# Indirect DMA calls, an attention load, the order of the steps and the split of the last block in a one-core transformer layer kernel

**Profile.** How to read it: one execution, slowest core, us unless ns; L and a number is a source line. 1 busy time by engine, 2 the same in 40 slices (tenths; PEclk the granted TensorE clock), 3 DMA queues, 4 the chain that set the end, 5 groups by cost and what they waited for, 6 DMA issues and landing times. The chain is left out here.

```text
span 1541.3 us, 27202 instructions
## 1 busy us (share of the span) xinstructions
PE 1337.8 (87%) x8496; PEld 599.7 (39%) x8497; DVE 552.9 (36%) x1704; ACT 1146.9 (74%) x1419; POOL 196.3 (13%) x239
## 2 busy tenths in 40 slices
PE   7759999999999999999999999999867786785681
PEld 4523333333333333333333333333344565653441
DVE  5703323133232332322323122112235565643644
ACT  4449999999999999999899999999734344432431
POOL 1000000000000000000000000000014433324264
PEclk9979999999999999999999999999879788998795
DMA  7675556655665556655565446439532244555533
GB/s 186 227 164 137 117 135 156 132 136 116 148 159 116 136 124 153 158 102 136 146 144 147 102 107 135 100 82 245 112 101 82 89 132 139 175 156 159 165 118 102
DMA packets 139538, 210.96 MB, mean 137 GB/s; under 512 B 56336, under 2 KB 102288, under 8 KB 130960
## 3 DMA queue, kind: packets, MB, share of 16 engines
q1 hardware_dynamic: 133328, 193.38, 50.9%
q0 software_dynamic: 6144, 16.79, 3.4%
HBM read 147.19 MB, written 67.11 MB: 139 GB/s over the span
## 5 line engine op out<-in xcount | busy, mean ns | idle before, releaser
L705 ACT ACTIVATE work<-ps 128x1024 f32<-128x1024 f32 x1024 | 951.5, 1084 | 71.7 <-DVE ps L541 37.8
L636 PE MATMUL ps<-work 128*32 128x512 f32 x4096 | 549.0, 608 | 0.0
L628 PE MATMUL ps<-Q_st,K_st 64*128 64x512 f32 (+3 forms) x2432 | 441.9, 430 | 44.3 <-ACT work L705 28.2
L628 PEld LDWEIGHTS ps<-Q_st,K_st 64*128 64x128 f32 x2432 | 231.5, 185 | 543.8 <-ACT work L705 452.8
L541 DVE TENSOR_TENSOR ps<-ps,small 128x128 f32<-128x128 f32 x512 | 153.5, 300 | 744.3 <-PE ps L628 742.7
L505 POOL COPY work<-V_all 128x256 f32 (+1 forms) x32 | 12.9, 403 | 924.5 <-PE ps L636 924.4
L636 PEld LDWEIGHTS ps<-work 128*32 128x32 f32 x4096 | 81.0, 108 | 114.3 <-issue 88.2
L2051 POOL DMA_INDIRECT xs_dram<-part,decay x64 | 67.1, 1049 | 81.4 <-DMA xs_dram<-part,decay 53.5
L2065 POOL DMA_INDIRECT xT<-y_dram,decay x64 | 67.0, 1047 | 78.7 <-DMA xT<-y_dram,decay 38.0
L2204 PE MATMUL ps<-ident,work 128*128 128x128 f32 x192 | 35.0, 312 | 27.8 <-DVE work L2278 13.3
L2222 PE MATMUL ps<-stack,work 128*128 x384 | 58.4, 302 | 0.4 <-DVE work L2283 0.3
(11 more groups left out here) (181 smaller groups left out, 1058.3 us busy)
## 6 DMA issues: line engine op xcount, KB each, us to landing
K_st<-halves_dram SPq DMA_DIRECT2D x256, 256.0 KB, 5.7
halves_dram<-work SPq DMA_DIRECT2D x64, 512.0 KB, 3.7
Q_st<-halves_dram SPq DMA_DIRECT2D x256, 128.0 KB, 5.6
work<-xs_dram SPq DMA_DIRECT2D x96, 128.0 KB
y_dram<-work SPq DMA_DIRECT2D x48, 256.0 KB
work<-in_L_attn_x SPq DMA_DIRECT2D x16, 512.0 KB, 4.9
attn_dram<-work SPq DMA_DIRECT2D x16, 256.0 KB, 6.7
work<-attn_dram SPq DMA_DIRECT2D x8, 512.0 KB
```

Of the source, the lines that this page charges most:

```text
L628: m = nc.tensor.matmul(ps[:, half_of(s, half) + c % 2, q0 % CH:q0 % CH + w], K_st[tile, par, a, s * P:(s + 1) * P], Q_st[tile, par, a, at: ...
L636: m = nc.tensor.matmul(ps[STRIP * c:STRIP * (c + 1), ACC + par], Vg[:, par, s], probs[:, probs_of(par, s), chunk(c)], start=s == 0, stop=s ...
L705: nc.scalar.activation(probs[:, probs_of(par, s), half * HALF:(half + 1) * HALF], src, ACT.Exp, scale=SCALE).then_inc(s_["exp_done"], 1)
```

**Starting point.**

| what | before |
|---|---|
| median of 3 runs | 1541.01 us (1538.05 to 1542.67) |
| the profiled execution's own time | 1543.51 us |
| its span in the trace | 1541.3 us |
| mean granted TensorE clock | 0.941 of full speed |
| busy: TensorE / ScalarE / VectorE / GpSimd | 87% / 74% / 36% / 13% |
| scatters, L2051 on GpSimd | 64 calls, 67.1 us busy, 1049 ns each; 81.4 us idle just before them, 53.5 of it ended by an earlier scatter's transfer |
| gathers, L2065 on GpSimd | 64 calls, 67.0 us busy, 1047 ns each; 78.7 us idle just before them, 38.0 of it ended by an earlier gather's transfer |
| busy in 1355 to 1475 us: TensorE / VectorE / ScalarE / GpSimd | 78.0 / 52.7 / 42.5 / 37.2 us of 120 |
| busy in 1475 to 1541 us: TensorE / VectorE / ScalarE / GpSimd | 32.6 / 30.5 / 14.7 / 40.0 us of 66 |

**Task.**

```python
def _layernorm(x, axis=-1, eps=1e-05):
    m = jnp.mean(x, axis=axis, keepdims=True)
    v = jnp.var(x, axis=axis, keepdims=True)
    return (x - m) / jnp.sqrt(v + eps)
...
    def _L0_ffn_ref(x, router_w, wg_r, wu_r, wd_r, wg_s, wu_s, wd_s):
...
        gs = jnp.einsum('td,ndm->tnm', flat, wg_s)
        us = jnp.einsum('td,ndm->tnm', flat, wu_s)
        out = jnp.einsum('tnm,nmd->td', jax.nn.silu(gs) * us, wd_s)
        logits = (flat @ router_w).astype(jnp.float32)
        probs = jax.nn.softmax(logits, axis=-1)
        weights, indices = jax.lax.top_k(probs, TOP_K)
        weights = weights / (weights.sum(axis=-1, keepdims=True) + 1e-09)
...
        g = jnp.einsum('td,edm->tem', flat, wg_r)
        u = jnp.einsum('td,edm->tem', flat, wu_r)
        h = jax.nn.silu(g) * u
        h = h * comb[:, :, None]
        out = out + jnp.einsum('tem,emd->td', h, wd_r)
        return out.reshape(orig_shape)
    x = L0_attn_x
    x = x + _layernorm(_L0_attn_ref(_layernorm(x, axis=-1), ...), axis=-1)
    x = x + _layernorm(_L0_ffn_ref(_layernorm(x, axis=-1), ...), axis=-1)
    return x
```

**Modification.**

- A scatter or gather call (gathers of the first half only) waited in pairs: every second call waited for the one just before it. Now each waits for the call two back, counted by semaphores of its own for each of the two choices.
- SC (r-1, 2) goes ahead of S1 (r+1), SC (r-1, 3) behind it, so two calls stand between the two factors' computations of a block and not four.
- The steps of blocks 3 and 4 are reordered.
- The attention and input loads of block 1 are issued ahead of the attention's last iterations' final weight load, not behind it.
- In the second half's expert loop the gathers of a block start every five slots instead of every four, the sums of the four blocks start at slots 7, 12, 17 and 22 instead of 6, 10, 14 and 18, and what follows the sums shifts with them.
- The last block is summed, normalised and stored as two parts of two tiles.

```diff
--- before.py
+++ after.py
@@ -490,10 +490,10 @@
 
                         wait(sp, "sc_ps", n * NHALF)
                         first_block["weights"](sp, 0)
+                        first_block["next_block"](sp)
             pairs(sp, pair)
             wait(sp, "sc_ps", B * H * NHALF)
             first_block["weights"](sp, 1)
-            first_block["next_block"](sp)
             store_att(NPAIR - 1)
 
         @block.gpsimd
@@ -1499,13 +1499,14 @@
         "ve1", "rs1", "ve2", "rs2", "sh2", "x1_sb", "x1_kept", "xn_sb", "lsub_sb", "ex_sb", "both_sb"))
     yn_sb, idx_sb, bn3_sb = sem("f_yn_sb"), sem("f_idx_sb"), sem("f_bn3_sb")
     put_sb, get_sb, tab_sb = sem("f_put_sb"), sem("f_get_sb"), sem("f_tab_sb")
-    put_done = [sem(f"put_done{i}") for i in range(2)]
+    put_done = [[sem(f"put_done{par}{i}") for i in range(2)] for par in range(2)]
     sg_ps, su_ps, silu_sb, hid_sb, sd_ps, zs_sb = (sem("f_" + n) for n in ("sg_ps", "su_ps", "silu_sb", "hid_sb", "sd_ps", "zs_sb"))
     xs_in = [sem(f"xs_in{i}") for i in range(3)]
     tr_ps, tr_sb, gu_ps, gate_sb, wb_sb, hr_sb, hT_ps, hT_sb, dn_ps, y_done = (sem("f_" + n) for n in (
         "tr_ps", "tr_sb", "gu_ps", "gate_sb", "wb_sb", "hr_sb", "hT_ps", "hT_sb", "dn_ps", "y_done"))
     y_out = [sem(f"y_out{i}") for i in range(2)]
-    yg_in = [sem(f"yg_in{i}") for i in range(2)]
+    yg_in = [[sem(f"yg_in{par}{i}") for i in range(2)] for par in range(2)]
+    yg_last = [sem(f"yg_last{i}") for i in range(2)]
     first_sb, sum_sb, ve3, rs3, sh3, zn_sb, res_sb = (sem("f_" + n) for n in ("first_sb", "sum_sb", "ve3", "rs3", "sh3", "zn_sb", "res_sb"))
     out_done = [sem(f"out_done{i}") for i in range(2)]
 
@@ -1521,6 +1522,9 @@
     tiles_at = lambda n: slice(n * CT, (n + 1) * CT)
     x1_of = lambda r: x1b if r == 0 else x1[:, tiles_at(r), :]
 
+    PARTS = [(n, 0, CT) for n in range(NB - 1)] + [(NB - 1, 0, CT // 2), (NB - 1, CT // 2, CT // 2)]
+    tiles_of_part = lambda q: [PARTS[q][0] * CT + PARTS[q][1] + j for j in range(PARTS[q][2])]
+
 
 
 
@@ -1530,51 +1534,51 @@
 
     NP = NT // 2
     ORDER = [("T1", 1), ("LA", 2), ("EX", 0), ("KX", 0), ("Y", 1), ("TP", 0, 0), ("TP", 0, 1), ("RK", 0), ("U", 0, 0), ("PL", 0), ("CA", 0),
-             ("S1", 1), ("U", 0, 1), ("N1", 1, 0), ("N1", 1, 1), ("LX", 2), ("H", 0, 0), ("S2", 1), ("H", 0, 1), ("N2", 1), ("SC", 0, 0), ("SC", 0, 1)]
+             ("S1", 1), ("SC", 0, 0), ("U", 0, 1), ("N1", 1, 0), ("N1", 1, 1), ("LX", 2), ("H", 0, 0), ("S2", 1), ("H", 0, 1), ("N2", 1), ("SC", 0, 1)]
     for r in (1, 2):
-        ORDER += [("T1", r + 1), ("LA", r + 2), ("D", r - 1, 0), ("Y", r + 1), ("Z", r - 1, 0), ("T2", r), ("D", r - 1, 1), ("S1", r + 1),
-                  ("SC", r - 1, 2), ("SC", r - 1, 3), ("LG", r), ("Z", r - 1, 1), ("N1", r + 1, 0), ("N1", r + 1, 1), ("LX", r + 2), ("U", r, 0), ("EX", r), ("U", r, 1), ("S2", r + 1),
+        ORDER += [("T1", r + 1), ("LA", r + 2), ("D", r - 1, 0), ("Y", r + 1), ("Z", r - 1, 0), ("T2", r), ("D", r - 1, 1), ("SC", r - 1, 2), ("S1", r + 1),
+                  ("SC", r - 1, 3), ("LG", r), ("Z", r - 1, 1), ("N1", r + 1, 0), ("N1", r + 1, 1), ("LX", r + 2), ("U", r, 0), ("EX", r), ("U", r, 1), ("S2", r + 1),
                   ("TP", r, 0), ("TP", r, 1), ("H", r, 0), ("RK", r), ("H", r, 1), ("N2", r + 1), ("PL", r), ("CA", r), ("SC", r, 0), ("SC", r, 1)]
-    ORDER += [("SC", 2, 2), ("SC", 2, 3), ("T2", 3), ("T1", 4), ("LA", 5), ("LG", 3), ("D", 2, 0), ("EX", 3), ("Z", 2, 0), ("Y", 4), ("D", 2, 1), ("TP", 3, 0), ("TP", 3, 1),
-              ("RK", 3), ("Z", 2, 1), ("S1", 4), ("PL", 3), ("SC", 3, 0), ("N1", 4, 0), ("N1", 4, 1), ("LX", 5), ("SC", 3, 1)]
-    ORDER += [("T1", 5), ("LA", 6), ("S2", 4), ("U", 3, 0), ("TB", 0, 0), ("Y", 5), ("N2", 4), ("SC", 3, 2), ("H", 3, 0), ("T2", 4), ("U", 3, 1), ("S1", 5),
-              ("TB", 0, 1), ("TB", 0, 2), ("LG", 4), ("N1", 5, 0), ("N1", 5, 1), ("LX", 6), ("SC", 3, 3), ("H", 3, 1), ("TB", 0, 3), ("EX", 4), ("D", 3, 0), ("S2", 5),
-              ("Z", 3, 0), ("FE", 0), ("D", 3, 1), ("TP", 4, 0), ("TP", 4, 1), ("Z", 3, 1), ("RK", 4), ("N2", 5), ("PL", 4), ("CA", 4), ("SC", 4, 0), ("SC", 4, 1)]
+    ORDER += [("D", 2, 0), ("SC", 2, 2), ("T2", 3), ("Z", 2, 0), ("T1", 4), ("LA", 5), ("LG", 3), ("Y", 4), ("EX", 3), ("D", 2, 1), ("S1", 4), ("SC", 2, 3), ("Z", 2, 1),
+              ("TP", 3, 0), ("TP", 3, 1), ("N1", 4, 0), ("U", 3, 0), ("RK", 3), ("N1", 4, 1), ("LX", 5), ("PL", 3), ("S2", 4), ("SC", 3, 0), ("N2", 4)]
+    ORDER += [("T1", 5), ("LA", 6), ("TB", 0, 0), ("TB", 0, 1), ("T2", 4), ("SC", 3, 1), ("H", 3, 0), ("Y", 5), ("LG", 4), ("SC", 3, 2), ("S1", 5), ("SC", 3, 3), ("U", 3, 1),
+              ("TB", 0, 2), ("TB", 0, 3), ("EX", 4), ("N1", 5, 0), ("N1", 5, 1), ("LX", 6), ("H", 3, 1), ("FE", 0), ("TP", 4, 0), ("D", 3, 0), ("Z", 3, 0), ("D", 3, 1),
+              ("S2", 5), ("TP", 4, 1), ("Z", 3, 1), ("RK", 4), ("N2", 5), ("PL", 4), ("CA", 4), ("SC", 4, 0), ("SC", 4, 1)]
     for r, i in ((5, -1), (6, 5)):
         ORDER += [("T1", r + 1), ("LA", r + 2), ("P", 0, i), ("T2", r), ("FR", 0, 2 * r - 10), ("P", 0, i + 1), ("LG", r), ("Y", r + 1), ("EX", r), ("FR", 0, 2 * r - 9),
-                  ("P", 0, i + 2), ("S1", r + 1), ("SC", r - 1, 2), ("SC", r - 1, 3), ("P", 0, i + 3), ("TP", r, 0), ("N1", r + 1, 0), ("P", 0, i + 4),
-                  ("TP", r, 1), ("RK", r), ("N1", r + 1, 1), ("LX", r + 2), ("P", 0, i + 5), ("PL", r), ("S2", r + 1), ("CA", r), ("N2", r + 1), ("SC", r, 0), ("SC", r, 1)]
-    ORDER += [("SC", 6, 2), ("SC", 6, 3), ("T2", 7), ("P", 0, 11), ("LG", 7), ("P", 0, 12), ("EX", 7), ("P", 0, 13), ("TP", 7, 0), ("P", 0, 14), ("TP", 7, 1), ("RK", 7), ("P", 0, 15), ("PL", 7)]
+                  ("P", 0, i + 2), ("SC", r - 1, 2), ("S1", r + 1), ("SC", r - 1, 3), ("P", 0, i + 3), ("TP", r, 0), ("N1", r + 1, 0), ("P", 0, i + 4),
+                  ("N1", r + 1, 1), ("LX", r + 2), ("TP", r, 1), ("RK", r), ("S2", r + 1), ("P", 0, i + 5), ("PL", r), ("CA", r), ("N2", r + 1), ("SC", r, 0), ("SC", r, 1)]
+    ORDER += [("SC", 6, 2), ("SC", 6, 3), ("P", 0, 11), ("T2", 7), ("P", 0, 12), ("LG", 7), ("EX", 7), ("P", 0, 13), ("TP", 7, 0), ("P", 0, 14), ("TP", 7, 1), ("RK", 7), ("P", 0, 15), ("PL", 7)]
     ORDER += [("SC", 7, j) for j in range(CT)]
     ORDER += [("P", 0, 16), ("TB", 1, 0), ("P", 0, 17), ("TB", 1, 1), ("P", 0, 18), ("TB", 1, 2), ("P", 0, 19), ("TB", 1, 3), ("P", 0, 20), ("FR", 1, 0), ("P", 0, 21),
               ("FR", 1, 1), ("P", 0, 22), ("FR", 1, 2), ("P", 0, 23), ("FE", 1), ("FR", 1, 3), ("U", 4, 0), ("P", 0, 24), ("H", 4, 0), ("P", 0, 25), ("U", 4, 1)]
 
-    behind = {i: [] for i in range(-1, NP + 2)}
+    behind = {i: [] for i in range(-1, NP + 12)}
     behind[-1] += [("H", 4, 1)]
     behind[0] += [("D", 4, 0), ("Z", 4, 0)]
     behind[1] += [("D", 4, 1), ("Z", 4, 1)]
-    behind[NP + 2] = []
-    for n, i in enumerate((6, 10, 14, 18)):
+    for n, i in enumerate((7, 12, 17, 22)):
         for j in range(CT):
-            behind[4 * n + j - 1].append(("GA", n, j))
+            behind[5 * n + j - 1].append(("GA", n, j))
         for k in range(4):
             behind[i + k].append(("SM", n, k))
         behind[i + 4] += [("ST", n, 0)]
         behind[i + 5] += [("ST", n, 1), ("F3", n)]
-        behind[i + 6].append(("N3", n, 0))
-        behind[i + 7].append(("N3", n, 1))
-        behind[i + 8].append(("AD", n))
+        behind[i + 7].append(("N3", n, 0))
+        behind[i + 8].append(("N3", n, 1))
+        behind[i + 9].append(("AD", n))
     for i in range(-1, NP + 2):
         ORDER += [("P", 1, i)] + behind[i]
     gathers = lambda n: [("GA", n, j) for j in range(CT)]
-    sums = lambda n: [("SM", n, k) for k in range(4)]
-    stats = lambda n: [("ST", n, 0), ("ST", n, 1)]
-    norm = lambda n: [("N3", n, 0), ("N3", n, 1)]
-    ORDER += gathers(4) + gathers(5) + [("U", 5, 0), ("H", 5, 0)] + behind[NP + 2] + [("U", 5, 1), ("H", 5, 1), ("U", 6, 0), ("D", 5, 0), ("D", 5, 1), ("Z", 5, 0), ("Z", 5, 1), ("U", 6, 1)]
+    sums = lambda q: [("SM", q, k) for k in range(4)]
+    stats = lambda q: [("ST", q, 0), ("ST", q, 1)]
+    norm = lambda q: [("N3", q, 0), ("N3", q, 1)]
+    last = behind[NP + 2] + behind[NP + 3]
+    ORDER += gathers(4) + [("U", 5, 0)] + last + [("H", 5, 0), ("U", 5, 1)] + gathers(5) + norm(3) + [("H", 5, 1), ("U", 6, 0), ("AD", 3), ("D", 5, 0), ("D", 5, 1), ("Z", 5, 0), ("Z", 5, 1), ("U", 6, 1)]
     ORDER += sums(4) + [("H", 6, 0)] + stats(4) + [("F3", 4)] + gathers(6) + [("U", 7, 0), ("H", 6, 1), ("D", 6, 0)] + norm(4) + [("D", 6, 1), ("Z", 6, 0), ("Z", 6, 1), ("U", 7, 1)]
     ORDER += sums(5) + [("H", 7, 0), ("AD", 4)] + stats(5) + [("F3", 5)] + gathers(7) + [("H", 7, 1), ("D", 7, 0), ("D", 7, 1)] + norm(5) + [("Z", 7, 0), ("Z", 7, 1)]
     ORDER += sums(6) + [("AD", 5)] + stats(6) + [("F3", 6)] + norm(6)
-    ORDER += sums(7) + stats(7) + [("F3", 7), ("AD", 6)] + norm(7) + [("AD", 7)]
```

(111 more changed lines are left out.)

**Outcome.** Change in run time: -2.4%.

| what | before | after |
|---|---|---|
| median | 1540.51 us (1538.05 to 1542.67, 4 runs) | 1504.24 us (1496.34 to 1505.85, 4 runs) |
| ratio, 95% interval | | 0.9755 [0.9717, 0.9793] |
| the same pair on another chip | 1544.69 us (7 runs) | 1503.12 us (4 runs), 0.9733 [0.9708, 0.9759] |
| the profiled execution's own time, its span | 1543.51, 1541.3 us | 1502.86, 1500.7 us |
| block 1's second norm begins | 1144.22 us | 1140.29 us |

The last four rows are stages marked by instructions that both kernels have, taken from the timelines of ScalarE and GpSimd. They add up to the two spans: 3.9 + 15.6 + 21.9 - 0.8 = 40.6 us less.

The account below looks back on a forecast made before the run. No engine is full behind the attention; waiting in fixed order bounds the time. Gains of 6 + 13 + 3 + 24 = 46 us, taken as 44, gave 1497 us, 8 times in 10 between 1482 and 1514.

Parts of the forecast that it names:

- the largest term: Second half's expert loop: VectorE's 28.6 us of stalls for gathers and late factors mostly go, 4 us left; 24 us gained.
- that of blocks 2 to 4: GpSimd's second factor comes earlier with two scatters between the factors, not four: 4.4 us a block, three times, 13 us.
- a smaller step: Reordering the steps of blocks 3 and 4, together with faster release of the scattered buffers: may add 3 us.
- that of block 1: TensorE's 6.32 us idle for the attention load goes when the load is issued earlier: 6 us gained.
- the end: Last block: halving shortens the sums behind the last gather by 1 or 2 us, an added factor costs about 1: 0.
- The feared opposite: Scatters and gathers: two calls always in flight lengthen transfers; part of the strongest way to slower, 1548 us, slower given 0.03.
- a small extra: Faster release of the scattered buffers, which with the reordering of blocks 3 and 4 may add 3 us.
- the risk: Blocks 3 and 4: reordered steps make TensorE wait for late inputs; part of the strongest way to slower, 1548 us.

**Why the prediction was right.**

The kernel became 2.45% faster (1540.51 to 1504.24 us, ratio 0.9755 [0.9717, 0.9793]); 1497 us with a range of 1482 to 1514 us had been forecast. The direction, the range and the largest term held. Of the other three terms, that of blocks 2 to 4 came out near the measured amount partly by luck, with a smaller step in it of the wrong sign; that of block 1 was a little too large; and the end cannot be told from the 0 forecast.

**Main cause: the second half's expert loop.** The forecast was 24 us here, because VectorE stood 28.6 us in three stalls: one for gathers, two for ScalarE, which waited for factors that GpSimd computes only behind eight gathers. The loop went from 106.8 to 84.9 us, 21.9 of the trace's 40.6 us, and the three stalls are gone. With nothing but the loop and the end changed, the kernel took 0.9812 [0.9769, 0.9855] of the time before, and its loop took 85.6 us. In all seven traces of kernels with the loop changed in full it took 84.1 to 86.3 us. The mechanism is two-sided, as forecast. With the old spacing of four slots alone put back, the loop took 94.4 us, and VectorE stood 4.85 and 6.97 us for ScalarE. With the gathers alone waiting in pairs again it took 92.6 us, with stalls of 6.58 and 5.18 us. Each alone gives more than half, together they give all: 9.5 and 7.6 us are lost singly, 21.9 us in common.

The reason is GpSimd's order. It does small computations that others wait for, and long rows of gather calls, in one queue. The Trainium skill's page "PSUM — Partial Sum Buffer", section "Engine vs sequencer instructions", says that GpSimd's queue is strictly first in, first out; the trace before agrees, a computation of 1.05 us started at 1423.87 us, right behind the last of eight gathers, and VectorE stood 10.34 us for ScalarE, which waited for its result.

**A wait for the call two back lets issue and transfer overlap.** Before, every second scatter or gather call waited for the one just before it. A call's issue is about 1.25 us, and in pairs the first call's issue overlapped with no transfer; the forecast had 1.3 us a pair come back. Sixteen gathers now take 26.3 us instead of 36.6 us from first start to last, 1.4 us less a pair. The feared opposite, that two calls always in flight lengthen the transfers, did not happen: a gather now starts 3.5 us behind the one two back on average, and before, over the same sixteen calls, the next pair started 3.75 us behind the start of the second gather that it waited for. The Trainium skill's page "DMA: Bandwidth & Descriptors", section "Anatomy of one DMA — SWDGE (gpsimd) path", gives about 2.0 us fixed and 436 KB a us for a transfer issued by GpSimd, an estimate of 2.3 us for these 128 KB. The trace has more: 2.7 us from the start of the issue for scatters (a pair took 3.94 us, its second call was issued at 1.27 us), and 3.0 to 4.6 us for gathers, which run beside the expert loop's loads and stores.

**Blocks 2 to 4: the amount agrees, its parts do not.** The forecast said that GpSimd's second factor of a block comes 4.4 us earlier when two scatters stand between the two factors and not four, that this holds three times, and that the time falls by the sum, 13 us; 3 us more were to come from the reordering of blocks 3 and 4 and earlier released buffers. The stretch from block 1's second norm to the first gather became 15.6 us shorter. Read from second norm to second norm, blocks 2 and 3 gave 9.8 us (8.3 us in a second trace of the changed kernel), blocks 4 and 5 together lost 0.4 us, block 6 gave 3.6 us and what follows 2.6 us, where nothing had been forecast. That the sum is near 16 us is luck.

At blocks 2 and 3 the interval between the factors fell from 10.8 and 10.7 us to 6.5 us, as forecast; at block 4 only from 10.8 to 8.3 us. Two things stood beside it that the price left out. The first is another wait that ended last, which the forecast had only as a small extra: ScalarE's second norm overwrites the buffer which the scatters of two blocks back read, and before the change it idled 5.45 and 4.37 us, ended by that transfer, 1.3 and 0.2 us behind the end of GpSimd's factors. By this trace an earlier factor alone would have gained nothing there; no run tried it. But the last of those scatters are the very calls that stand between the factors, so both waits became shorter together, and no run tells the two waits apart. The second stands in the timeline of VectorE and of GpSimd after, at block 3:

```profile
1168.67 0.16 DVE L1753 TENSOR_TENSOR small<-small 128x4 f32<-128x4 f32 x1
1170.52 1.05 POOL L1723 TENSOR_TENSOR small<-small 128x4 f32<-128x4 f32 x1
```

The forecast had the scatter that moved ahead of the first factor fill a gap in which GpSimd waits anyway. At block 2 there is one (4.51 us). At block 3 six scatter calls now stand in a row, and the first factor starts 1.7 us behind the input it needs, where before it started 0.1 us behind it.

With the scatters' old place put back around blocks 2 and 3, the interval from factor to factor rose from 6.5 to 9.4 us, and the two norm distances by 3.0 us in all; the kernel was no slower (ratio 0.9700 [0.9660, 0.9740] to the kernel before beside it, 0.9733 [0.9708, 0.9759] for the changed kernel on another chip). With their waits alone put back to pairs the time was 1503.14 us against 1503.12 us for the changed kernel beside it. With place and waits both put back it was 1508.34 us (1504.88 to 1510.05, against 1500.31 to 1506.97), and the norms of blocks 2 and 3 were 24.5 and 23.4 us apart again, 7.9 us more in all. So in these two blocks the place alone gives the whole gain and the waits alone 5 of 8 us. In the time both at once are worth some 5 us, with a spread nearly as large, where the forecast had 9 us for two blocks.

**Reordering blocks 3 and 4 was forecast as a small gain; it costs.** With the old order of these two blocks put back and all else changed, the kernel took 1496.91 us (1493.48 to 1500.93) against 1503.12 us beside it, and the stretch 3.3 us less. With the old order block 4's second norm comes 26.9 us behind block 3's and block 5's 17.1 us behind that; with the new order it is 24.4 and 26.5 us. In the trace the new order has ScalarE copy block 5's transposed input only behind block 4's second norm, and has the projection that reads it stand behind block 4's transposes on TensorE: TensorE idled 6.28 us there, ended by that copy, and the projection began 9.8 us later than in the old order. The reordering moved other steps as well, so this path is read from the traces and not isolated by a run. The forecast named the risk, that reordered steps make TensorE wait for late inputs, but its sum had the reordering as a gain.

What carries the gain at block 6 and behind is not settled: the changed places of the scatters in the later blocks and some moved steps of blocks 5 to 7 stand there, and no run told these apart. Chance is as large: the same code took from 205.1 to 211.7 us for the whole stretch in four traces.

**Block 1: 6 us forecast, about 4 us measured.** TensorE had waited 6.32 us for block 1's attention load, and the forecast took all of it. With the load issued earlier that wait is gone, but another now comes last: the read of block 0's logits by VectorE, 2.27 us. From block 0's second norm to block 1's it is 33.1 us for 37.5 us. This term was priced by the whole idle time, where it should have been the distance to the next wait. The load was never put back alone, and with it and all other steps of this stage as before a second trace had a wait of 4.16 us and 36.0 us from norm to norm, so the 4 us are uncertain by 2.

**The end: 0 forecast, no difference shown.** The stage took 67.4 us for 66.6 us, but in eight traces with the same changed code for the end it took from 65.2 to 68.2 us. Halving the last block brought the last sum of the result from 13.0 us to 11.9 us behind the start of the last gather. The span still ends 20.5 us behind that start, as before, since the end comes 8.7 us behind that sum instead of 7.4 us. Why is open.

**What to carry to other kernels.**

Look for short computations which others wait for behind long rows of transfer calls in one engine's queue: moving them apart and making the rows faster both pay, and each gives part of the other's gain. Before an interval on the chain is priced, find the wait that ends next, by every engine that stands there: here a buffer's release ended 0.2 and 1.3 us behind the factors, so by the trace earlier factors alone would not have moved the norm, and what helped was that the calls between the factors were also those that release the buffer. Where steps are moved forward in a fixed order, list on every engine what then stands behind a step that waits: block 4's second norm came 2.5 us earlier, and the norm of block 5 behind it took 9.4 us longer.

**What was not expected of the hardware.**

TensorE's granted clock in the loop was 0.83 of full speed before and 0.92 after, with the same work in less time (0.94 in the second trace of the changed kernel, 0.90 and 0.89 with the spacing or the gathers' waits put back, where stalls of 5 to 7 us are back). Full speed is 2.4 GHz, the other level 1.2 GHz.

The same code also differs from run to run by this: block 4's projection, 16 matmuls, took 3.70 us in both traces of the whole change, and 6.68 us with the spacing of the loop put back, whose code is the same up to there; over these matmuls the granted clock was 1.00 of full speed in the first two and 0.55 in the last. The distance between the second norms around it was 24.4 and 27.8 us. In this kernel a stage of the routing stretch is thus known to 3 us at best from one trace, as much as some parts of the change are worth.
